# Front convolution: input projection as one product a chunk, depthwise 3x3 as nine multiply-adds on VectorE

## The chip, the cores and the metric

The kernel runs on one core of a Trainium2 chip. It is written in Bass: each engine has its own instruction stream, and the streams meet only at semaphores that the program names. TensorE multiplies, ScalarE applies activation functions, VectorE and GpSimd work elementwise, and SyncE issues DMA transfers. The metric is device time in microseconds of one launch. The kernel before took 8756.42 us, the median of three runs (8751.63 to 8762.56).

## The reference, cut to what matters

The input is four images of 64 x 64 tokens with 128 channels. A convolution block is followed by attention and a mixture of experts; only the front of the convolution block is touched here. It computes, per image:

```
left, right = split(x, 2)                         # 64 channels each
right = silu(bn(right @ cv1_w.T))
xz = right @ in_proj_w.T                          # 64 -> 256
xh, z = split(xz, 2)                              # 128 channels each
xh = depthwise_conv3x3(xh, dw_w) + dw_b           # one 3x3 filter a channel, zero padded
xh = silu(xh)                                     # goes to a state scan in 4 directions
gate = silu(z)
l = silu(bn(left @ cv2_w.T)); l = bn(l)
l = relu(bn(conv3x3(l, c1_w)))                    # 64 -> 64, dense
l = relu(bn(conv3x3(l, c2_w)))                    # 64 -> 64, dense
l = relu(l @ c3_w.T + c3_b)
```

The four directions of the scan are the 4096 positions of `xh` by rows, by columns, and each of these reversed.

## The kernel before

Stages run one after the other with a barrier between them: `prepare` (weights, and products of weights), `conv_front`, `state_scan`, `conv_back`, `attention`, `experts`. `conv_front` keeps channels on the 128 partitions and works on one image at a time, in 8 chunks of 512 positions (`CHUNKS`, `BANK`; a chunk is 8 rows of 64). Everything is float32. An image passes through two loops.

- The input loop. TensorE transposes the image's tokens into `ps_tr` (L305), VectorE copies them to `x_ch` (L386). TensorE then makes the 1x1 product of both halves into `ps_in` (L310), ScalarE applies silu into `act_in` (L348, two buffers), and VectorE writes the result into padded images with one border position on each side: `pad_l` from the left half (L392) and `pad_r` from the right half (L395).
- The main loop. Steps g = 0 to 10, of which c1 has chunk g, c2 chunk g-2 and c3 chunk g-3. For chunk g TensorE folds the input projection and the depthwise filter into six products of the padded right half (`taps` holds the projection weights times the filter taps; two taps share a product because `pad_r` holds the image twice, shifted by a row) into `ps_xh`, then one product for the gate (L319), then six products of conv c1 interleaved with six of conv c2 (L295), then c3 (L338). `product` on L295 is the helper of `ps_xh`, c1 and c2, so the trace puts them all on that line. ScalarE empties each of these: silu of `ps_xh` into `dirs[0]` (L355), silu of the gate (L359), relu of c1 twice into `pad2` (L362), relu of c2 (L369), relu of c3 (L375).

There is one PSUM buffer for each of `ps_xh`, `ps_gate`, `ps_c1`, `ps_c2`, `ps_c3`, so a product waits until ScalarE has emptied the one before. After chunk 7 VectorE makes the other three directions out of `dirs[0]` (L399 to L403). These copies stand ahead of the next image's copies (L386) in VectorE's stream. SyncE stores, in the order of its own stream, gate chunks, left chunks and the four directions (2 MB each), and loads the next image in 8 parts right after this image's transposes. `gate_sb` and `left_sb` have two buffers, each with its own semaphore for the store. The state scan starts when all of these stores have landed.

Of the kernel before, what the change touches and what calls it, by code (L numbers as in the profile page):

```python
# [22 lines left out]
ALU = mybir.AluOpType  # L23
# [4 lines left out]
P = 128  # L28
# [10 lines left out]
PRODUCTS = 6  # L39

# [12 lines left out]
class Columns:  # L53
# [16 lines left out]
    ("xh", P), ("gate", P), ("dw", PRODUCTS * P), ("dw_b", 1),  # L70
# [20 lines left out]
    ("taps", PRODUCTS * P), ("dt", DIRS * P), ("neg_a", DIRS * STATES), ("cv_out", P),  # L91
# [9 lines left out]
def prepare(nc, weights, constants, constants16, w, c, c16, d, bias16):  # L101

    with ExitStack() as ctx:
        sb = lambda name, shape, dt=F32: ctx.enter_context(nc.sbuf_tensor(name, shape, dt))
        sem = lambda name: ctx.enter_context(nc.semaphore(name))
# [38 lines left out]
        def _(dve):  # L144
            dve.wait_ge(loaded, 48)

            for t in range(PRODUCTS):
                nc.vector.tensor_tensor(DERIVED.of(d, "taps")[:, t * P:(t + 1) * P], WEIGHTS.of(w, "xh"),
                                        WEIGHTS.of(w, "dw")[:, t * P:(t + 1) * P], ALU.mult)

# [5 lines left out]
            for k in range(DIRS):  # L156
# [32 lines left out]
                                           op0=ALU.mult, op1=ALU.mult)  # L189

# [16 lines left out]
def conv_front(nc, x, w, c, d, scan_in, gate, left):  # L207


    with ExitStack() as ctx:  # L210
# [8 lines left out]
        pad_l, pad_r, pad2 = (sb(n, [P, PAD, PAD]) for n in ("pad_l", "pad_r", "pad2"))  # L219
# [10 lines left out]
        xh_done, xh_silu, gate_done, gate_silu = sem("xh_done"), sem("xh_silu"), sem("gate_done"), sem("gate_silu")  # L230
# [4 lines left out]
        block = ctx.enter_context(nc.Block())  # L235

# [7 lines left out]
        LOW, HIGH = slice(0, HALF), slice(HALF, P)  # L244
# [5 lines left out]
        def _(sp):  # L250
# [5 lines left out]
            with sp.Fori(0, IMAGES) as b:  # L256

                sp.wait_ge(transposed, b * CHUNKS + CHUNKS)
                load_x((b + 1) % IMAGES)
                for g in range(CHUNKS + 3):  # L260
                    if g < CHUNKS:
                        sp.wait_ge(gate_silu, b * CHUNKS + g + 1)
                        sp.dma_start(gate[b, :, g * BANK:(g + 1) * BANK], gate_sb[:, g % 2, :]).then_inc(gate_stored[g % 2], 16)
                    if g == CHUNKS:
                        sp.dma_start(scan_in[b, 0], dirs[0][:, :].rearrange("p (c t) -> p c t", t=STEP)).then_inc(dirs_stored, 16)
                    if g > CHUNKS:
                        k = g - CHUNKS
# [15 lines left out]
        def _(pool):  # L283
            for tile in (pad_l, pad_r, pad2, conv2):
# [3 lines left out]
        def _(pe):  # L288
            in1x1, gate_w, c3 = WEIGHTS.of(w, "in1x1"), WEIGHTS.of(w, "gate"), WEIGHTS.of(w, "c3")
            taps, c1, c2 = DERIVED.of(d, "taps"), WEIGHTS.of(w, "c1"), WEIGHTS.of(w, "c2")  # L290
# [8 lines left out]
            with pe.Fori(0, IMAGES) as b:  # L299
# [7 lines left out]
                for g in range(CHUNKS):  # L307
                    pe.wait_ge(x_copied, first + g + 1)
                    pe.wait_ge(in_silu, first + g)
                    nc.tensor.matmul(ps_in[:, :], in1x1, x_ch[:, g * BANK:(g + 1) * BANK], start=True, stop=True).then_inc(in_done, 1)  # L310
# [1685 lines left out]
```

## Time and profile before

| | us |
|---|---|
| median of three runs | 8756.42 |
| the profiled execution | 8769.88 |
| its span, first to last instruction | 8767.9 |
| DMA of the last direction issued (L275), image 3 | 592.78 |
| first DMA of the scan (L469) | 604.23 |

The span and the trace come from the profiled execution, which is 13.5 us slower than the median. `conv_front` with `prepare` is the first 604 us of the span, 6.9% of it. The instruction trace gives each instruction's start, length and the idle time of its engine before it, with what ended that idle time. A float32 product of 128 x 512 shows as two MATMUL records, so six products are "x12".

### The profile page before, as it was taken

What the parts mean: (1) busy time and instruction counts of PE and PEld (TensorE: products, weight loads), DVE (VectorE), ACT (ScalarE), POOL (GpSimd) and SP (SyncE); (2) the same over time, 40 slices, a digit from 0 to 9 for tenths busy, and PEclk for the clock granted to TensorE, in tenths of its full rate; (3) what the DMA queues carried; (4) which work ended last, traced back from release to release, by engine and by line L of the source; (5) the groups of instructions that cost most, each with busy time, mean ns of one, the idle gap of its engine ahead of it and who ended that gap; (6) DMA issues with size and microseconds to landing.
All of it is one profiled execution on the core that took longest, in us unless ns stands there. A gap on an engine that the chain in (4) does not pass through costs nothing. (4 is left out here: it accounts for less than half of the span.)

```text
span 8767.9 us, 142458 instructions
## 1 busy us (share of the span) xinstructions
PE 6836.0 (78%) x41552; PEld 2540.4 (29%) x41584; DVE 7065.1 (81%) x6838; ACT 5092.2 (58%) x7567; POOL 3680.1 (42%) x1881
## 2 busy tenths in 40 slices
PE   7977777777777777777655498989898988889777
PEld 2322222222222222222222222222222222222344
DVE  2129999999999999999755687878787877878688
ACT  2335555555555555555444277767776767777522
POOL 0018888888888888888600000000000000000166
PEclk9989999999999999999877699999999999999999
DMA  3234444444444444444455301010101011110122
GB/s 102 73 138 162 165 168 167 168 166 159 166 169 169 167 166 161 166 168 165 163 189 191 103 19 32 16 36 13 38 12 36 12 39 20 30 33 18 34 67 68
DMA packets 381056, 906.54 MB, mean 103 GB/s; under 512 B 65594, under 2 KB 154554, under 8 KB 377802
## 3 DMA queue, kind: packets, MB, share of 16 engines
q1 hardware_dynamic: 380636, 900.85, 31.4%
q8 instruction: 274, 4.49, 0.2%
q14 instruction: 146, 1.20, 0.0%
HBM read 747.68 MB, written 152.99 MB: 103 GB/s over the span
## 5 line engine op out<-in xcount | busy, mean ns | idle before, releaser
L1554 DVE TENSOR_REDUCE at_top<-at_ring 128x2 f32<-128x1024 f32 (+2 forms) x2384 | 2608.1, 1129 | 460.1 <-PE at_ring L1374 237.3
L1499 ACT ACTIVATE at_weights<-at_ring,d 128x1024 f32<-128x1024 f32 (+3 forms) x2304 | 2340.7, 1041 | 824.8 <-PE at_ring L1397 461.2
L733 POOL TENSOR_TENSOR ss_drive<-ss_b_sb,ss_dx 128x1024 f32<-128x1024 f32 x1028 | 2409.3, 2356 | 409.5 <-DVE ss_h L827 364.7
L827 DVE TENSOR_TENSOR_SCAN ss_h<-ss_ps_decay,ss_carry,ss_drive 128x1024 f32<-128x1024 f32 x1025 | 2403.8, 2345 | 64.9 <-POOL ss_drive L733 60.2
L654 ACT ACTIVATE ss_ps_decay<-ss_delta,d 128x512 f32 (+1 forms) x2053 | 1399.5, 682 | 1378.8 <-DVE ss_h L827 1378.8
L539 PE MATMUL ss_ps_y<-ss_hc,c 128*128 128x512 f32 x4104 | 1993.0, 606 | 136.9 <-POOL ss_bc L782 136.9
L1547 POOL TENSOR_TENSOR at_o_out<-at_o_sb,at_inverse 128x512 f32<-128x512 f32 x64 | 81.3, 1271 | 3840.1 <-DMA at_inverse<-shares 3840.1
L1446 PE MATMUL at_ps_o<-at_weights,at_v_sb 128*32 128x256 f32 (+2 forms) x16896 | 1393.9, 402 | 14.1 <-ACT at_weights L1499 12.5
L836 DVE TENSOR_TENSOR ss_hc<-ss_h,ss_ps_c 128x1024 f32<-128x1024 f32 x1025 | 1251.5, 1221 | 89.1 <-PE ss_ps_c L529 51.2
L529 PE MATMUL ss_ps_c<-ss_bc,c 96*128 (+1 forms) x2052 | 636.2, 392 | 783.8 <-DVE ss_hc L836 763.0
L1384 PE MATMUL at_ring<-at_k_sb,at_q_sb 48*128 48x512 f16 (+3 forms) x4768 | 915.8, 382 | 275.1 <-ACT at_weights L1499 153.1
L1397 PE MATMUL at_ring<-at_q_sb,at_k_sb 51*128 51x512 f16 (+3 forms) x4612 | 877.3, 377 | 207.8 <-DVE at_top L1554 179.5
L539 PEld LDWEIGHTS ss_ps_y<-ss_hc,c 128*128 128x128 f32 x4104 | 787.1, 193 | 825.1 <-issue 529.9
L529 PEld LDWEIGHTS ss_ps_c<-ss_bc,c 96*128 96x128 bf16 x2052 | 137.0, 99 | 1613.4 <-DVE ss_hc L836 1455.7
L1397 PEld LDWEIGHTS at_ring<-at_q_sb,at_k_sb 51*128 51x128 f16 x4612 | 222.7, 93 | 1170.9 <-DVE at_top L1554 596.2
L1446 PEld LDWEIGHTS at_ps_o<-at_weights,at_v_sb 128*32 128x32 f32 x16896 | 336.4, 109 | 524.0 <-issue 455.6
L1384 PEld LDWEIGHTS at_ring<-at_k_sb,at_q_sb 48*128 48x128 f16 x4768 | 234.4, 95 | 650.3 <-ACT at_weights L1499 461.9
L1715 PE MATMUL ex_ps_e<-w,ex_xn_ch 128*128 128x512 f32 x512 | 264.7, 598 | 53.7 <-DVE ex_product L1859 52.0
L1374 PE MATMUL at_ring<-c 64*128 64x128 bf16 x4232 | 302.2, 223 | 0.0
L399 DVE COPY cf_dir<-cf_dir 128x4096 f32<-128x4096 f32 x4 | 15.2, 3798 | 354.6 <-ACT cf_dir L355 354.6
L1770 POOL TENSOR_TENSOR ex_half<-ex_product 128x512 f32<-128x512 f32 x128 | 161.9, 1265 | 183.9 <-DVE ex_product L1859 183.9
L784 POOL MEMSET ss_carry<- 128x32 f32 x1 | 0.1, 125 | 569.2 <-POOLq L210 569.2
(195 smaller groups left out, 6208.9 us busy)
## 6 DMA issues: line engine op xcount, KB each, us to landing
ss_b_sb<-b_rows SPq DMA_DIRECT2D x1032, 512.0 KB, 3.7
cb_y<-scan_out SPq DMA_DIRECT2D x20, 2048.0 KB, 10.3
ss_x_in<-scan_in SPq DMA_DIRECT2D x66, 512.0 KB, 5.8
scan_in<-cf_dir SPq DMA_DIRECT2D x16, 2048.0 KB, 6.9
scan_out<-ss_y_sb SPq DMA_DIRECT2D x64, 512.0 KB, 5.8
ex_att<-attended SPq DMA_DIRECT2D x68, 256.0 KB, 2.8
values<-cb_v_sb SPq DMA_DIRECT2D x64, 256.0 KB, 2.2
at_v_sb<-values SPq DMA_DIRECT2D x8, 2048.0 KB, 17.6
```

The source lines that it names most:

```text
L529: last = nc.tensor.matmul(ps_c[:, i * BANK:(i + 1) * BANK], select[:, n * P:(n + 1) * P], bc[:, ds(half(q) + i * BANK, BANK)], start=True, ...
L539: nc.tensor.matmul(ps_y[:, bank(i)], ident, hc[:, n % 2, bank(i)], start=False, stop=(n == STATES - 1)).then_inc(summed, 1)
L654: nc.scalar.activation(ps_decay[:, at:at + BANK], delta[:, ds(half(q) + i * BANK, BANK)], ACT.Exp, scale=neg_a[:, ds(direction(q) * STATES ...
L733: nc.gpsimd.tensor_tensor(drive[:, n % RING, :], b_sb[:, n % RING, :], dx[:, ds(half(q), STEP)], ALU.mult).then_inc(driven, 1)
L827: nc.vector.tensor_tensor_scan(h[:, n % 2, :], decay_of(n), drive[:, n % RING, :], initial=carry[:, ds(((q % SCAN_CHUNKS + SCAN_CHUNKS - 1 ...
L836: nc.vector.tensor_tensor(hc[:, n % 2, :], h[:, n % 2, :], ps_c[:, :], ALU.mult).then_inc(multiplied, 1)
L1374: last = nc.tensor.matmul(outs[e], ident16[half][rows], mask[half][rows], start=False, stop=half == 1)
L1384: last = nc.tensor.matmul(outs[e], q_sb[rows, j, p, t * P:(t + 1) * P], k_sb[rows, r, p, kk * BANK:kk * BANK + width], start=True, stop=no ...
L1397: last = nc.tensor.matmul(outs[e], k_sb[rows, r, p, y * P:(y + 1) * P], q_sb[rows, i, p, off:BANK], start=True, stop=not diag)
L1446: last = nc.tensor.matmul(ps_o[h * SLOT:(h + 1) * SLOT, first:end], v_sb[:, r, y, h * SLOT:(h + 1) * SLOT], weights[:, x % 2, h // 2, h % ...
L1499: nc.scalar.activation(weights[:, x % 2, p, :, off:BANK], ring[place][:, :].rearrange("p (e q) -> p e q", q=BANK)[:, :, off:BANK], ACT.Exp ...
L1554: nc.vector.reduce_max(top[:, :, p, t, kk], ring[slot][:, :].rearrange("p (e q) -> p e q", q=BANK)[:, :, 0:width], AX.X).then_inc(maxed, 1)
```

## The change

The depthwise filter leaves TensorE. TensorE now makes one product for the projection (`xh_w`) and one for the gate in the input loop, straight from `act_in`. ScalarE copies the projection into a padded image `pad_x`, and VectorE applies the nine taps: one multiply and eight multiply-adds, on a pair of chunks at a time (18 instructions of 128 x 512 a pair, 72 an image), into `mixed` (two pairs of buffers). ScalarE's silu from `mixed` to `dirs[0]` (128 x 1024 a pair) stands in the main loop at g = 3, 5, 7 and 9. `pad_r` and its copies go, and so does the product of taps in `prepare`, which gains a barrier behind it. The weights shrink by 759 columns.

```diff
-    ("xh", P), ("gate", P), ("dw", PRODUCTS * P), ("dw_b", 1),
+    ("xh", P), ("gate", P), ("dw", TAPS), ("dw_b", 1),
...
-            for t in range(PRODUCTS):
-                nc.vector.tensor_tensor(DERIVED.of(d, "taps")[:, t * P:(t + 1) * P], WEIGHTS.of(w, "xh"),
-                                        WEIGHTS.of(w, "dw")[:, t * P:(t + 1) * P], ALU.mult)
...
+    nc.clear_and_free_semaphores([loaded, products, exp_done, chain])
+    nc.all_engine_barrier()
...
+        mixed = sb("mixed", [P, 4, BANK])
...
+                for g in range(CHUNKS):
+                    sp.wait_ge(gate_silu, b * CHUNKS + g + 1)
+                    sp.dma_start(gate[b, :, g * BANK:(g + 1) * BANK], gate_sb[:, g % 2, :]).then_inc(gate_stored[g % 2], 16)
+                for h in range(CHUNKS):
+                    sp.wait_ge(c3_relu, b * CHUNKS + h + 1)
+                    sp.dma_start(left[b, :, h * BANK:(h + 1) * BANK], left_sb[0:HALF, h % 2, :]).then_inc(left_stored[h % 2], 16)
+                    if h == CHUNKS - 2:
+                        sp.wait_ge(xh_silu, b * CHUNKS + CHUNKS)
                         sp.dma_start(scan_in[b, 0], dirs[0][:, :].rearrange("p (c t) -> p c t", t=STEP)).then_inc(dirs_stored, 16)
+                for k in range(1, DIRS):
+                    sp.wait_ge(turned, b * (DIRS - 1) + k)
+                    sp.dma_start(scan_in[b, k], dirs[k][:, :].rearrange("p (c t) -> p c t", t=STEP)).then_inc(dirs_stored, 16)
...
+                for g in range(CHUNKS + 1):
+                    if g < CHUNKS:
+                        pe.wait_ge(x_copied, first + g + 1)
+                        pe.wait_ge(in_silu, first + g)
+                        nc.tensor.matmul(ps_in[:, :], in1x1, x_ch[:, g * BANK:(g + 1) * BANK], start=True, stop=True).then_inc(in_done, 1)
+                    if g:
+                        h = g - 1
+                        pe.wait_ge(in_silu, first + h + 1)
+                        pe.wait_ge(xh_copied, first + h)
+                        nc.tensor.matmul(ps_xh[:, :], xh_w, act_in[:, h % 2, :], start=True, stop=True).then_inc(xh_done, 1)
+                        pe.wait_ge(gate_silu, first + h)
+                        nc.tensor.matmul(ps_gate[:, :], gate_w, act_in[:, h % 2, :], start=True, stop=True).then_inc(gate_done, 1)
                 for g in range(CHUNKS + 3):
                     if g < CHUNKS:
                         pe.wait_ge(padded, first + min(g + 2, CHUNKS))
-                        pe.wait_ge(xh_silu, first + g)
-                        for t in range(PRODUCTS):
-                            last = product(ps_xh[:, :], pad_r, g, taps, P, t)
-                        last.then_inc(xh_done, 1)
-                        pe.wait_ge(gate_silu, first + g)
-                        nc.tensor.matmul(ps_gate[:, :], gate_w, window(pad_r, g, 1, 1), start=True, stop=True).then_inc(gate_done, 1)
                         pe.wait_ge(c1_relu, first + g)
...
+                    if g:
+                        h = g - 1
+                        act.wait_ge(xh_done, first + h + 1)
+                        nc.scalar.activation(inner(pad_x, h, ALL), rows_of(ps_xh[:, :]), ACT.Copy).then_inc(xh_copied, 1)
+                        act.wait_ge(gate_done, first + h + 1)
+                        act.wait_ge(gate_stored[h % 2], (b * (CHUNKS // 2) + h // 2) * 16)
+                        nc.scalar.activation(gate_sb[:, h % 2, :], ps_gate[:, :], ACT.Silu).then_inc(gate_silu, 1)
...
+                        if h % 2:
+                            act.wait_ge(tapped, (b * (CHUNKS // 2) + h // 2 + 1) * PAIR_TAPS)
+                            if h == 1:
+                                act.wait_ge(dirs_stored, b * DIRS * 16)
+                            nc.scalar.activation(dirs[0][:, (h - 1) * BANK:(h + 1) * BANK], mixed[:, h // 2 % 2 * 2:h // 2 % 2 * 2 + 2, :], ACT.Silu,
+                                                 bias=WEIGHTS.of(w, "dw_b")).then_inc(xh_silu, 2)
...
+            def depthwise(b, g):
+
+                pair = b * (CHUNKS // 2) + g // 2
+                dve.wait_ge(xh_copied, b * CHUNKS + min(g + 3, CHUNKS))
+                dve.wait_ge(xh_silu, b * CHUNKS + max(g - 2, 0))
+                for t in range(TAPS):
+                    for i in range(2):
+                        out = rows_of(mixed[:, g // 2 % 2 * 2 + i, :])
+                        near = window(pad_x, g + i, t // 3, t % 3)
+                        if t == 0:
+                            nc.vector.tensor_scalar(out, near, taps[:, 0:1], None, ALU.mult).then_inc(tapped, 1)
+                        else:
+                            dve.wait_ge(tapped, pair * PAIR_TAPS + 2 * t + i - 1)
+                            nc.vector.scalar_tensor_tensor(out=out, in0=near, scalar=taps[:, t:t + 1], in1=out,
+                                                           op0=ALU.mult, op1=ALU.add).then_inc(tapped, 1)
...
-                    for part, higher in ((LOW, 1), (HIGH, 0)):
-                        last = nc.vector.tensor_copy(inner(pad_r, g, part, higher), rows_of(act_in[HIGH, g % 2, :]))
                     last.then_inc(padded, 1)
+                for g in range(0, CHUNKS, 2):
+                    depthwise(b, g)
```

On TensorE, the end of the input loop and the first three steps of the main loop of an image; before:

```order
L310 MATMUL cf_ps_in<-cf_x_ch,w 128x512
L295 MATMUL cf_ps_xh<-cf_pad_r,d 128x512 x6
L319 MATMUL cf_ps_gate<-cf_pad_r,w 128x512
L295 MATMUL cf_ps_c1<-cf_pad_l,w 64x512 x6
L295 MATMUL cf_ps_xh<-cf_pad_r,d 128x512 x6
L319 MATMUL cf_ps_gate<-cf_pad_r,w 128x512
L295 MATMUL cf_ps_c1<-cf_pad_l,w 64x512 x6
```

and with the change:

```order
L309 MATMUL cf_ps_in<-cf_x_ch,w 128x512
L314 MATMUL cf_ps_xh<-cf_act_in,w 128x512
L316 MATMUL cf_ps_gate<-cf_act_in,w 128x512
L314 MATMUL cf_ps_xh<-cf_act_in,w 128x512
L316 MATMUL cf_ps_gate<-cf_act_in,w 128x512
L293 MATMUL cf_ps_c1<-cf_pad_l,w 64x512 x13
```

The seven products that stood between two chunks of c1 are gone; the chunks of c1 (six products each, and the first of the third chunk) now follow one another.

On VectorE, the end of an image; before, with the last chunk's writes into the padded images first:

```order
L392 TENSOR_SCALAR cf_pad_l<-cf_act_in,w 64x8x64 x2
L395 COPY cf_pad_r<-cf_act_in 64x8x64 x2
L399 COPY cf_dir1<-cf_dir0 128x4096
L401 COPY cf_dir2<-cf_dir0 128x4096
```

and with the change, where the row of `cf_pad_l` holds all eight chunks:

```order
L418 TENSOR_SCALAR cf_pad_l<-cf_act_in,w 64x8x64 x16
L401 TENSOR_SCALAR cf_mixed<-cf_pad_x,w 128x512 x2
L403 ISA
L404 SCALAR_TENSOR_TENSOR cf_mixed<-cf_pad_x,w,cf_mixed 128x512
L403 REGISTER_ALU
L404 SCALAR_TENSOR_TENSOR cf_mixed<-cf_pad_x,w,cf_mixed 128x512
...
L404 SCALAR_TENSOR_TENSOR cf_mixed<-cf_pad_x,w,cf_mixed 128x512
L425 REGISTER_ALU
L426 COPY cf_dir1<-cf_dir0 128x4096
L428 COPY cf_dir2<-cf_dir0 128x4096
```

The 72 multiply-adds of an image stand between the last write to `pad_l` and the turns.

On ScalarE, the last steps of the main loop; before:

```order
L355 ACTIVATE cf_dir0<-cf_ps_xh,w 128x512
L359 ACTIVATE cf_gate_sb<-cf_ps_gate 128x512
L362 ACTIVATE cf_pad2<-cf_ps_c1,d,w 64x8x64 x2
L369 ACTIVATE cf_conv2<-cf_ps_c2,d,w 64x512
L375 ACTIVATE cf_left_sb<-cf_ps_c3,w 64x512
L369 ACTIVATE cf_conv2<-cf_ps_c2,d,w 64x512
L375 ACTIVATE cf_left_sb<-cf_ps_c3,w 64x512
L369 ACTIVATE cf_conv2<-cf_ps_c2,d,w 64x512
L375 ACTIVATE cf_left_sb<-cf_ps_c3,w 64x512 x2
```

and with the change:

```order
L365 ACTIVATE cf_pad2<-cf_ps_c1,d,w 64x8x64 x2
L372 ACTIVATE cf_conv2<-cf_ps_c2,d,w 64x512
L375 REGISTER_ALU
L378 ACTIVATE cf_dir0<-cf_mixed,w 128x1024
L384 ACTIVATE cf_left_sb<-cf_ps_c3,w 64x512
L372 ACTIVATE cf_conv2<-cf_ps_c2,d,w 64x512
L384 ACTIVATE cf_left_sb<-cf_ps_c3,w 64x512
L372 ACTIVATE cf_conv2<-cf_ps_c2,d,w 64x512
L375 ISA
L378 ACTIVATE cf_dir0<-cf_mixed,w 128x1024
L384 ACTIVATE cf_left_sb<-cf_ps_c3,w 64x512 x2
```

The last piece of `dirs[0]` was written at g = 7 and is now written at g = 9, behind the last relu of c2.

## Rows read from the trace of the kernel before

**Rows 1.** Windows: us, busy us (count) per engine, clock, DMA share, GB/s.
```profile
0.00:600.00 600.00, 512.92 (x1484) 186.38 (x1484) 123.01 (x196) 169.66 (x231) 12.15 (x8) 0.94 0.29 100
```

**Rows 2.** Timeline, TensorE, two chunks of the main loop: start us, us, operation.
```profile
236.07 5.42 PE L295 MATMUL cf_ps_xh<-cf_pad_r,d 128*128 128x512 f32 x12
247.47 1.02 PE L338 MATMUL cf_ps_c<-cf_conv,w 128*64 128x512 f32 x2
248.43 5.42 PE L295 MATMUL cf_ps_xh<-cf_pad_r,d 128*128 128x512 f32 x12
```

**Rows 3.** Timeline, tail of image 0, start of image 1; last row image 3.
```profile
160.42 4.05 PE L295 MATMUL cf_ps_c<-cf_pad,w 128*64 128x512 f32 x9 [1.69 <-ACT cf_conv L369]
166.72 4.05 PE L295 MATMUL cf_ps_c<-cf_pad,w 128*64 128x512 f32 x9 [0.95 <-ACT cf_conv L369]
172.88 0.68 ACT L375 ACTIVATE cf_left_sb<-cf_ps_c,w 64x512 f32<-64x512 f32 x1
173.71 1.04 PE L338 MATMUL cf_ps_c<-cf_conv,w 128*64 128x512 f32 x2 [1.66 <-ACT cf_left_sb L375]
174.69 1.09 PE L305 MATMUL cf_ps_tr<-c,cf_x_tok 128*128 128x128 f32 x8
...
574.31 1.56 ACT L362 ACTIVATE cf_pad<-cf_ps_c,d,w 64x512 f32<-64x512 f32 x2 [4.70 <-PE cf_ps_c L295]
```

**Rows 4.** Timeline, input loops of image 0 and of image 1, TensorE.
```profile
42.08 1.02 PE L310 MATMUL cf_ps_in<-cf_x_ch,w 128*128 128x512 f32 x2
...
180.10 1.02 PE L310 MATMUL cf_ps_in<-cf_x_ch,w 128*128 128x512 f32 x2
182.08 1.10 PE L310 MATMUL cf_ps_in<-cf_x_ch,w 128*128 128x512 f32 x2 [0.96 <-ACT cf_act_in L348]
199.54 7.43 PE L295 MATMUL cf_ps_xh<-cf_pad_r,d 128*128 128x512 f32 x12
```

**Rows 5.** Timeline, VectorE, the turns of image 0 and the copies of image 1.
```profile
152.48 3.81 DVE L399 COPY cf_dir<-cf_dir 128x4096 f32<-128x4096 f32 x1 [88.36 <-ACT cf_dir L355]
158.41 2.28 DVE L403 COPY cf_dir<-cf_dir 128x4096 f32<-128x4096 f32 x1
...
175.38 1.29 DVE L386 COPY cf_x_ch<-cf_ps_tr 128x512 f32<-128x512 f32 x2 [14.69 <-PE cf_ps_tr L305]
```

**Rows 6.** Groups by line and form: count, busy us, mean ns of one, idle before.
```profile
L623 ACT ACTIVATE ss_plus<-ss_small 128x1024 f32<-128x1024 f32 x65 | 67.8, 1043 | 0.0
L1141 DVE SCALAR_TENSOR_TENSOR cb_lo<-cb_ps_q,d,cb_hi 128x512 f16<-128x512 f32 x16 | 12.0, 751 | 54.3 <-ACT cb_hi L1066 54.3
...
L148 DVE TENSOR_TENSOR d<-w 128x128 f32<-128x128 f32 x6 | 1.3, 284 | 13.6 <-DMA c<-constants 13.6
```

**Rows 7.** SyncE's queue by time, and landings of issues in 160:163 and 176:178.
```profile
176.38 1.18 SPq L275 DMA_DIRECT2D scan_in<-cf_dir  x1
180.49 10.61 SPq L253 DMA_DIRECT2D cf_x_tok<-x_in  x8
...
592.78 1.17 SPq L275 DMA_DIRECT2D scan_in<-cf_dir  x1
604.23 0.37 SPq L469 DMA_DIRECT2D ss_x_in<-scan_in  x1
...
scan_in<-cf_dir SPq DMA_DIRECT2D x1, 2048.0 KB, 6.8
...
scan_in<-cf_dir SPq DMA_DIRECT2D x1, 2048.0 KB, 12.2
left_dram<-cf_left_sb SPq DMA_DIRECT2D x1, 128.0 KB, 6.7
```

**Rows 8.** Windows: after image 0's loads, image 1's input loop, later stage.
```profile
50.00:58.00 8.00, 5.84 (x6) 1.50 (x6) 5.72 (x13) 1.65 (x3) 0.00 (x0) 0.51 0.14 42
...
187.00:204.00 17.00, 13.16 (x15) 4.22 (x15) 10.67 (x23) 3.88 (x5) 0.00 (x0) 0.51 0.51 128
...
4500.00:4600.00 100.00, 57.36 (x186) 29.43 (x186) 50.66 (x138) 51.64 (x81) 0.00 (x0) 0.81 0.51 179
```

More of the change, by code:

```diff
@@ L39 @@
 PRODUCTS = 6
+TAPS = 9
 DIRS, STATES, DT_RANK = 4, 16, 4
@@ L283, in _ @@
         def _(pool):
-            for tile in (pad_l, pad_r, pad2, conv2):
+            for tile in (pad_l, pad_x, pad2, conv2):
                 nc.gpsimd.memset(tile[:, :, :], 0.0).then_inc(cleared, 1)
@@ L288, in _ @@
         def _(pe):
-            in1x1, gate_w, c3 = WEIGHTS.of(w, "in1x1"), WEIGHTS.of(w, "gate"), WEIGHTS.of(w, "c3")
-            taps, c1, c2 = DERIVED.of(d, "taps"), WEIGHTS.of(w, "c1"), WEIGHTS.of(w, "c2")
+            in1x1, xh_w, gate_w, c3 = (WEIGHTS.of(w, n) for n in ("in1x1", "xh", "gate", "c3"))
+            c1, c2 = WEIGHTS.of(w, "c1"), WEIGHTS.of(w, "c2")
             ident = CONSTANTS.of(c, "ident")
@@ L306, in _ @@
                     last.then_inc(transposed, 1)
[L307 to L310, printed above, removed]
+                for g in range(CHUNKS + 1):
[10 more added lines that the diff above has]
+                        nc.tensor.matmul(ps_gate[:, :], gate_w, act_in[:, h % 2, :], start=True, stop=True).then_inc(gate_done, 1)
                 for g in range(CHUNKS + 3):
@@ L344, in _ @@
                 first = b * CHUNKS
-                for g in range(CHUNKS):
-                    act.wait_ge(in_done, first + g + 1)
-                    act.wait_ge(padded, first + max(g - 1, 0))
-                    nc.scalar.activation(act_in[:, g % 2, :], ps_in[:, :], ACT.Silu, bias=WEIGHTS.of(w, "in_bias"),
-                                         scale=WEIGHTS.of(w, "in_scale")).then_inc(in_silu, 1)
-                act.wait_ge(dirs_stored, b * DIRS * 16)
+                act.wait_ge(tapped, b * (CHUNKS // 2) * PAIR_TAPS)
+                for g in range(CHUNKS + 1):
+                    if g < CHUNKS:
+                        act.wait_ge(in_done, first + g + 1)
+                        act.wait_ge(padded, first + max(g - 1, 0))
+                        act.wait_ge(gate_done, first + max(g - 1, 0))
+                        nc.scalar.activation(act_in[:, g % 2, :], ps_in[:, :], ACT.Silu, bias=WEIGHTS.of(w, "in_bias"),
+                                             scale=WEIGHTS.of(w, "in_scale")).then_inc(in_silu, 1)
+                    if g:
[5 more added lines that the diff above has]
+                        nc.scalar.activation(gate_sb[:, h % 2, :], ps_gate[:, :], ACT.Silu).then_inc(gate_silu, 1)
                 act.wait_ge(c2_done, first)
@@ L387, in _ @@
                 dve.wait_ge(c1_done, first)
-                dve.wait_ge(gate_done, first)
                 for g in range(CHUNKS):
```

44 lines of the change are left out of this document (13 added, 31 removed).

## The prediction

> **What bounds the kernel now.** I read the windows by stage first: the front is 600 of 8768 us, and in it TensorE is busy 513 us, VectorE 123 and ScalarE 170 [rows 1]. Then the timeline of a main-loop chunk: the six products of `ps_xh` take 5.42 us, the next chunk's begin 12.36 us after (248.43 - 236.07), and between them lie the gate, c1 with c2, and c3, without a gap worth naming [rows 2]. Twelve matmul records run in about 5.16 us, one product in 0.86. So TensorE sets the end of the main loop, and ScalarE's relus cost nothing there because the products of `ps_xh` cover them. The tail shows what they cost uncovered: c2 alone repeats every 6.30 us (166.72 - 160.42), which is 5.16 of products and a wait for one relu [rows 3]. From the step at 160.42 to the next image's transposes it is 14.27 us [rows 3]. The input loop waits for ScalarE instead: two products lie 1.98 us apart, of which 0.96 is waiting, and it lasts 19.4 us (180.10 to 199.54) [rows 4]. An image repeats every 138 us (180.10 - 42.08) [rows 4]. At the end, the last direction's DMA is issued at 592.78 and the scan starts at 604.23 [rows 7].
>
> **The main loop, M = start of c1 of chunk 0.** Six `ps_xh` products and the gate leave every one of 8 chunks: 7 x 0.86 = 6.0 us each, 48 us an image. But c1 has one PSUM buffer, so the relus of c1 now stand open between two steps. A relu pair of c1 takes 1.56 us, so one takes 0.78, and the 6.30 of the tail step holds one [rows 3]. A step with the pair alone is 6.30 + 0.78 = 7.1 (g = 0, 1), with the pair and c2's relu 6.30 + 1.56 = 7.9 (g = 2 to 7); c3 fits inside that wait. The step that stood at 160.42 comes at M + 14.2 + 47.3 = M + 61.5. Behind it come the 14.27 of the old tail and the new silu of 128 x 1024, 1.04 us [rows 6], which sits in the chain ahead of the last relus of c3: transposes may begin at M + 76.8.
>
> **VectorE.** No row has this multiply-add from SBUF to SBUF. Nearest is a scalar_tensor_tensor of 128 x 512 with one operand in PSUM, 0.75 us [rows 6]; less than 512 elements at the rate of the 4096-element copy reversed (2.28 us, so 0.29) it can't be [rows 5]. I take 0.75 with no overlap: 13.5 us a pair, 54 an image. All of it is hidden. Pair 0 and 1 start at M; pair 2 waits for the silu of pair 0 at g = 3 (about M + 31) and is wanted at g = 7 (about M + 61); pair 3 runs from M + 47 to its use at M + 74. That leaves 27 us for 18 instructions; only at 1.5 us apiece does the path feel them. The padding copies that go (L395) were hidden too.
>
> What is late next is the turns. `dirs[0]` used to be complete at g = 7; now the last silu starts when relu c3's row at 172.88 did, M + 61.5 + 12.5 = M + 74.0, and ends at M + 75.0. The three turns take 8.2 us (152.48 to 158.41 + 2.28) [rows 5] and end at M + 83.3. Before, they lay under c2's last steps. In VectorE's stream they stand ahead of the next image's copies, so TensorE makes two chunks of transposes and stops. The first copy comes at M + 83.4 instead of about M + 77.5. From first copy to first input product it was 4.7 us (175.38 to 180.10) [rows 4, 5]; I take 5.1, for TensorE has idled: M + 88.5.
>
> **The input loop.** It now has three products a chunk, 3 x 0.86 = 2.58 us, above ScalarE's chain of 1.98 [rows 4]. Alone it takes 2.0 + 7 x 2.58 and some latency, about 21.5 us. What I think holds it is a store. ScalarE's silu of gate chunk 2 waits until gate chunk 0 has been stored, and in SyncE's stream that store stands behind the eight loads of the next image, whose issue took 10.6 us [rows 7]. Those start after the transposes: M + 88.9 to M + 99.5. The loads in turn share the DMA queue with the directions. The row to look at is a 128 KB store issued just after a direction: 6.7 us to land; and a direction issued close behind another: 12.2 us, against 6.8 alone [rows 7]. So transfers finish about in order, at 6.3 us for 2 MB. Direction 0 goes out at M + 76.5, lands at 83.3; the others are issued as the turns end and land by M + 102; the loads end near M + 108.5; gate chunk 0 lands about M + 109.5. Unhindered, that silu would have run near M + 98. Before, the gate was stored in the main loop, long after all this.
>
> From M + 109.5: the silu, 0.6 and 0.14 of latency, then 12 products (gate 3; input 5 to 7; projection 4 to 7; gate 4 to 7), 10.3 us, and 0.3 at the end. TensorE restarts on a low clock: the same twelve records took 7.43 us after image 1's input loop, whose granted clock was 0.51, against 5.42 [rows 2, 4, 8]. That is 2.0 us. Next M: 122.8 us after the last.
>
> **The clock in the main loop.** New is a wait of two to three microseconds in each step. The tail had waits of 0.95 and 1.69 us [rows 3] and kept full clock into the transposes (eight in 1.09 us); the input loop with 0.96 of every 1.98 us waiting lost it [rows 4, 8]. Between these the trace doesn't decide. Bounds: no fall, or one in each of 10 steps at 2.0 us. I take 2 falls, 4 us an image: period 126.8.
>
> The Trainium skill speaks against this change here. In "TensorE: Matmul & The Clock Gate", section "A second HAM failure mode: psum-queue depth-cycling", it says that short idle stretches between groups of matmuls, as PSUM buffers are cycled, make the clock go back and forth so that throughput suffers. By that rule falls would be many, the third rival below; this trace agrees with it in a later stage, where the clock was 0.81 [rows 8], and disagrees in the tail.
>
> **Start and end.** `prepare` loses six tensor_tensors, 1.3 us [rows 6], and 0.39 MB of weights, about 1.2 us at 6.3 us for 2 MB; the barrier is in no row, between 0 and 2 us, I take 1. So 1.5 us earlier, image 0's input loop starts at 40.6. Its loads met an empty queue: DMA was nearly done by 50 us (share 0.14 after) [rows 8], and its silu of gate 2 is due at 50.6, so no stall: M0 = 40.6 + 21.5 = 62.1. M3 = 62.1 + 3 x 126.8 = 442.5. After it 4 us of falls, the last direction's landing at 102, and 0.7 to the scan's start: 549.2, against 604.2. That is 55 us less. Everything behind the barrier is unchanged.
>
> The sum is made against the profiled execution, 8769.9, which becomes 8715; the median is 13.5 us lower, so I forecast 8701. Differences under 0.2% (17 us) can't be told from none here.
>
> **The rivals.**
> - No store stall: SyncE's and the queue's backlog is gone before gate 2 wants its buffer, as in image 0. For it: a gate store is small. Against it: the 6.7 us row. The period loses 122.8 - (88.5 + 21.5 + 2.0) = 10.8 us, three times: 8669.
> - The clock falls at each step: 8 more falls an image, 4 x 16 = 64 us back: 8765, no change. For it the row at 0.81, against it the tail.
> - Slower: the clock stays low through the main loop, because its bursts between waits don't bring it back as the long `ps_xh` stretches did. Then 10 steps cost 5.16 more each and c3 0.86 each of 8: 58 us, less the 4 counted, 4 times: 216 back, 8917. It decides from 18 us lost an image (55 + 16, over 4). Against it: one unbroken stretch after image 1's input loop brought the clock back within its 7.43 us.
> - VectorE late: at 1.9 us a multiply-add (waits on `tapped` not hidden behind the other chunk) pairs 2 and 3 take 34 us against 30 and 27; 11 us an image: 8745. Nothing in the rows is that slow.
>
> **How the numbers follow.** Forecast 0.50, its own range 8680 to 8722; no stall 0.18; many falls 0.15; low clock 0.08; VectorE late 0.04; unforeseen 0.05. The range takes the no-stall case with no falls (8669 - 16 = 8653) and ends near the many-falls case: 8655 to 8762. Faster: 0.50 + 0.18 + half of many falls and of the last two = 0.80. Same 0.10, slower 0.10.
>
> **What would show it.** Right: c1 steps 7.1 and 7.9 us apart; VectorE idle ahead of pairs 2 and 3 until ScalarE's silu; x_ch copies starting with the end of the third turn; in images 1 to 3 ScalarE's third gate silu waiting for a DMA some 10 us, in image 0 not. Wrong: if granted clock in the main loop is well under 1, if the multiply-adds stand 1.5 us apart, or if the gate store lands before the loads do.

## The result and the profile after

The changed kernel takes 8697.24 us (median of 4 executions, 8687.43 to 8711.89) against 8754.03 for the kernel before: ratio 0.9931, interval 0.9918 to 0.9944, so 49 to 72 us less. A second set of executions gave 8695.5 us and 0.9939. The forecast was 8701.

First the windows by stage, as in [rows 1]: the front up to the scan's first product, and all that follows.

```profile
0.00:537.00 537.00, 369.91 (x1165) 143.98 (x1165) 278.12 (x414) 186.42 (x252) 12.27 (x9) 0.91 0.33 114
537.00:8710.00 8173.00, 6322.00 (x40100) 2355.18 (x40100) 6943.48 (x6642) 4922.27 (x7331) 3667.98 (x1872) 0.94 0.31 103
```

The front went from 607.6 us (the scan's first product in the first profile) to 536.9. TensorE's busy time in it fell by 143 us to 370, VectorE's rose by 155 to 278. The shortening is half of what TensorE lost. The timeline of TensorE in image 0 shows where the rest went; the last brackets hold the wait ahead of an instruction and what ended it.

```profile
69.55 5.34 PE L293 MATMUL cf_ps_c<-cf_pad_l,w 128*64 128x512 f32 x12 [1.80 <-ACT cf_pad L365]
76.59 0.61 PE L293 MATMUL cf_ps_c<-cf_pad_l,w 128*64 128x512 f32 x1 [1.70 <-issue]
84.47 0.61 PE L293 MATMUL cf_ps_c<-cf_pad_l,w 128*64 128x512 f32 x1 [2.51 <-ACT cf_conv L372]
94.04 0.61 PE L293 MATMUL cf_ps_c<-cf_pad_l,w 128*64 128x512 f32 x1 [1.68 <-ACT cf_conv L372]
101.92 0.61 PE L293 MATMUL cf_ps_c<-cf_pad_l,w 128*64 128x512 f32 x1 [1.69 <-ACT cf_conv L372]
...
131.84 4.05 PE L293 MATMUL cf_ps_c<-cf_pad,w 128*64 128x512 f32 x9 [0.95 <-ACT cf_conv L372]
140.01 1.56 PE L338 MATMUL cf_ps_c<-cf_conv,w 128*64 128x512 f32 x2 [2.84 <-ACT cf_left_sb L384]
148.04 2.38 PE L303 MATMUL cf_ps_tr<-c,cf_x_tok 128*128 128x128 f32 x9 [4.57 <-DVE cf_x_ch L413]
```

With M (the start of c1 of chunk 0) at 62.4, the steps stand 7.04 and 7.88 us apart (69.55 to 76.59 to 84.47), each begun after a wait, which the trace puts down to ScalarE's relus (at 76.59 it names no releaser). One is longer, 9.57 us (84.47 to 94.04): the clock. The same stretch in a second profile of the same kernel, e0_again below, has the same wait of 2.51 us and a step of 7.88 us; under its two rows stand the windows of both, this profile's first, where the granted clock is the third number from the end.

```profile
84.73 0.61 PE L293 MATMUL cf_ps_c<-cf_pad_l,w 128*64 128x512 f32 x1 [2.51 <-ACT cf_conv L372]
92.61 0.61 PE L293 MATMUL cf_ps_c<-cf_pad_l,w 128*64 128x512 f32 x1 [1.69 <-ACT cf_conv L372]
...
84.00:97.00 13.00, 10.85 (x40) 4.00 (x42) 1.83 (x4) 4.47 (x6) 0.00 (x0) 0.87 0.00 0
84.00:97.00 13.00, 10.59 (x48) 4.08 (x50) 3.26 (x6) 4.74 (x6) 0.00 (x0) 1.00 0.04 10
```

At the end of the image TensorE waits 4.57 us for VectorE to copy what it has transposed; before, it was VectorE's copy that waited for TensorE [rows 5]. VectorE and SyncE's queue at the end of image 1 (M = 185.9):

```profile
244.48 1.41 DVE L404 SCALAR_TENSOR_TENSOR cf_mixed<-cf_pad_x,w,cf_mixed 128x512 f32<-128x512 f32 x2
262.76 3.68 DVE L426 COPY cf_dir<-cf_dir 128x4096 f32<-128x4096 f32 x1 [16.88 <-ACT cf_dir L378]
266.37 2.28 DVE L428 COPY cf_dir<-cf_dir 128x4096 f32<-128x4096 f32 x1
268.57 2.28 DVE L430 COPY cf_dir<-cf_dir 128x4096 f32<-128x4096 f32 x1
270.77 1.28 DVE L413 COPY cf_x_ch<-cf_ps_tr 128x512 f32<-128x512 f32 x2
```

The multiply-adds are done at 245.9; VectorE then waits 16.88 us for the last silu, turns three directions, and only then copies the next image.

```profile
264.18 0.44 SPq L270 DMA_DIRECT2D scan_in<-cf_dir  x1
...
267.08 4.46 SPq L273 DMA_DIRECT2D scan_in<-cf_dir  x3
277.39 12.86 SPq L255 DMA_DIRECT2D cf_x_tok<-x_in  x8
290.50 19.82 SPq L264 DMA_DIRECT2D gate_dram<-cf_gate_sb  x8
```

Issuing the eight x loads takes 12.86 us here; the first gate store goes out at 290.50, although its data were ready at 282.5. The view of ScalarE beside it:

```profile
281.92 0.60 ACT L359 ACTIVATE cf_gate_sb<-cf_ps_gate 128x512 f32<-128x512 f32 x1 [0.34 <-PE cf_ps_gate L316]
...
286.13 0.60 ACT L356 ACTIVATE cf_pad_x<-cf_ps_xh 128x512 f32<-128x512 f32 x1
295.44 0.60 ACT L359 ACTIVATE cf_gate_sb<-cf_ps_gate 128x512 f32<-128x512 f32 x1 [8.71 <-DMA gate_dram<-cf_gate_sb]
```

That is the store stall of the prediction, 8.71 us; all of it in the list of waits:

```profile
DVE cf_mixed L401 <- ACT cf_dir L378: 63.0, 8, 11.5
ACT cf_gate_sb L359 <- DMA gate_dram<-cf_gate_sb: 27.0, 4, 8.8
```

### The profile page after: what moved, and what is told of

Its sections match the earlier page's. It is cut to its first block and busy times, and to the rows that moved or that the text cites. A ratio compares the mean times of both kernels' runs of the same rounds, so it can differ in the third digit from the quotient of the medians.

```text
span 8710.1 us, 142413 instructions
## 1 busy us (share of the span) xinstructions
PE 6691.9 (77%) x41264; PEld 2499.2 (29%) x41264; DVE 7221.6 (83%) x7056; ACT 5108.7 (59%) x7583; POOL 3680.2 (42%) x1881
## 5 line engine op out<-in xcount | busy, mean ns | idle before, releaser
L1473 PE MATMUL at_ps_o<-at_weights,at_v_sb 128*32 128x256 f32 (+2 forms) x16896 | 1392.1, 402 | 13.3 <-ACT at_weights L1526 12.5
L863 DVE TENSOR_TENSOR ss_hc<-ss_h,ss_ps_c 128x1024 f32<-128x1024 f32 x1025 | 1252.2, 1222 | 90.8 <-PE ss_ps_c L556 52.9
L1401 PEld LDWEIGHTS at_ring<-c 64*128 64x128 bf16 x4232 | 205.4, 99 | 66.8 <-issue 10.9
L293 PE MATMUL cf_ps_c<-cf_pad_l,w 128*64 128x512 f32 x384 | 177.6, 614 | 51.0 <-ACT cf_conv L372 37.0
```

The lines of the kernel that those rows point to most:

```text
L863: nc.vector.tensor_tensor(hc[:, n % 2, :], h[:, n % 2, :], ps_c[:, :], ALU.mult).then_inc(multiplied, 1)
L1401: last = nc.tensor.matmul(outs[e], ident16[half][rows], mask[half][rows], start=False, stop=half == 1)
L1473: last = nc.tensor.matmul(ps_o[h * SLOT:(h + 1) * SLOT, first:end], v_sb[:, r, y, h * SLOT:(h + 1) * SLOT], weights[:, x % 2, h // 2, h % ...
```

## The experiments

Each is an edit of the changed kernel. The median is compared with runs of the kernel before on the same chip, and a few microseconds don't show in it: the stages behind the front, with the same instructions in every kernel, took between 8145 and 8178 us in 14 profiled executions. So the main measure is the start of the scan's first product, "front" below; in two executions of the changed kernel it was 536.9 and 534.9, 535.9 in the mean. The column "falls" counts in how many of the four images the clock fell behind the wait of 2.51 us, to be seen in a step of 9.4 to 9.6 us in place of 7.88; a fall costs 1.7 us, and the profile of the section above has four.

| run | front, us | falls | median, us | ratio to before, interval |
|---|---|---|---|---|
| e0_again | 534.9 | 3 | 8695.5 | 0.9939 (0.9922 to 0.9955) |
| e1_eight_gate_buffers | 505.2 | 4 | 8670.31 | 0.9904 (0.9887 to 0.9920) |
| e2_x_after_gate | 503.2 | 2 | 8661.75 | 0.9899 (0.9882 to 0.9915) |
| e3_early_silu | 532.5 | 3 | 8688.96 | 0.9929 (0.9912 to 0.9945) |
| e4_one_tap | 535.8 | 4 | 8701.57 | 0.9926 (0.9907 to 0.9945) |
| e5_taps_13 | 534.9 | 3 | 8694.02 | 0.9926 (0.9910 to 0.9943) |
| e6_taps_17 | 580.3 | 3 | 8738.4 | 0.9976 (0.9966 to 0.9985) |
| e7_filler | 528.0 | 0 | 8683.55 | 0.9914 (0.9897 to 0.9930) |
| e8_before_again | 602.6 | - | 8749.88 | one execution |
| e9_lag_three | 470.4 | 0 | 8630.56 | 0.9854 (0.9837 to 0.9872) |
| e10_silu_and_buffers | 479.1 | 2 | 8638.24 | 0.9865 (0.9847 to 0.9882) |
| e11_all | 421.2 | 0 | 8582.49 | 0.9796 (0.9778 to 0.9814) |

**Both kernels once more** (e0_again, e8_before_again, nothing edited).

> The changed kernel once more, unaltered, as the measure beside the others. Its front reached the scan's first product at 536.9 us of its profile against 607.6 before, 70.7 less, but the whole is only 57 us shorter. Either the 13 us are chance in one profiled execution of the later stages (then a second profile has its attention stage, 3355.9 us, near the 3348.0 of before, and the time falls nearer 8685), or the later stages really take longer behind the earlier start (then attention is again near 3356 and the time 8697 within 10).

> The kernel before once more, unaltered, for a second profile beside the first. The front was 70.7 us shorter in the profile of the changed kernel, its median time only 57 to 60 us less. If the missing 11 to 14 us are chance in one profiled execution, the front of this one is not 607.6 but nearer 595, or its later stages are longer than in the first profile (8160.3 us from the scan's first product to the end). If they are real, this one again has a front of 606 to 609 and later stages of about 8150, shorter than the 8151 to 8178 of the changed kernels.

The front repeats within 5 us, 607.6 and 602.6 before, 536.9 and 534.9 after: 69 us between the means. Of the 2 us between the two after, 1.7 is one fall less. The later stages don't: 8160.3 and 8145.3 before, 8173.2 and 8150.8 after, of which attention makes 6.2 of 15.0 us before (3348.0 and 3341.8) and 14.7 of 22.4 after (3355.9 and 3341.2). The 11 to 14 us that the medians lack lie inside that spread and inside the interval of 49 to 72; nothing shows that they are given back for a reason.

**What the gate store's stall is worth.** Eight buffers for the gate (chunks 2 to 5 in `mixed`, 6 and 7 in `left_sb`):

```diff
-                        act.wait_ge(gate_stored[h % 2], (b * (CHUNKS // 2) + h // 2) * 16)
-                        nc.scalar.activation(gate_sb[:, h % 2, :], ps_gate[:, :], ACT.Silu).then_inc(gate_silu, 1)
+                        if h < 2:
+                            act.wait_ge(gate_stored[h], b * (CHUNKS // 2) * 16)
+                        if h >= 6:
+                            act.wait_ge(left_stored[h % 2], b * (CHUNKS // 2) * 16)
+                        nc.scalar.activation(gate_of(h), ps_gate[:, :], ACT.Silu).then_inc(gate_silu, 1)
...
+                for i in range(2):
+                    dve.wait_ge(gate_stored[i], (b + 1) * (CHUNKS // 2) * 16)
                 for g in range(0, CHUNKS, 2):
                     depthwise(b, g)
```

> The gate's eight chunks of an image get eight buffers (two of gate_sb, four of mixed, two of left_sb, which all lie free in the input loop), so ScalarE never waits for a gate store there; VectorE's first multiply-adds wait for those stores instead. Theory, the stall is a price of its own on the path: the 27.0 us in 4 waits go, the input loops of images 1 to 3 take 21.5 us, the scan's first product comes at 508 to 512 instead of 536.9, time 8668 to 8673. Rival, something is late behind it (the multiply-adds that now wait for the stores, or the same bytes later on): the period stays at 123 us and the time within 10 us of the changed kernel.

and, with two buffers as in the change, the x loads behind the gate stores:

```diff
-                sp.wait_ge(transposed, b * CHUNKS + CHUNKS)
-                load_x((b + 1) % IMAGES)
                 for g in range(CHUNKS):
                     sp.wait_ge(gate_silu, b * CHUNKS + g + 1)
                     sp.dma_start(gate[b, :, g * BANK:(g + 1) * BANK], gate_sb[:, g % 2, :]).then_inc(gate_stored[g % 2], 16)
+                sp.wait_ge(transposed, b * CHUNKS + CHUNKS)
+                load_x((b + 1) % IMAGES)
```

> SyncE issues the next image's x loads after the eight gate stores instead of ahead of them. Theory, the first gate store is late because 2 MB of x and their 12.9 us of issuing stand ahead of it, while the directions' 8 MB are done soon after it is issued: the stall of 8.7 us falls to under 2 in images 1 to 3, scan's first product at 511 to 518, time 8671 to 8680. Rival, the directions alone hold the store back: the stall stays at 6 us or more, and the time within 10 us of the changed kernel's.

Both theories hold, and both fronts come out below what was expected: 30.7 and 32.7 us below 535.9. e2 had 1.5 falls fewer than the mean of the changed kernel, 2.6 us of its 32.7. Between images with the same number of falls, an image takes 9.8 to 10.4 us less (from the row behind the 2.51 us to that of the next image, without a fall: 121.52 us in e0_again, 111.38 in e2). That is more than the 8.3 to 8.8 us of one stall, because the stall is followed by TensorE's restart at low clock: the granted clock is 0.51 from 294 to 301 us in the changed kernel, and 1.00 from 156 to 175 us in e1 and from 154 to 174 in e2, where the same products run without a stall. In e2 the wait is nearly gone, by the view of that line's instructions:

```profile
  DMA gate_dram<-cf_gate_sb: 3.1, 3
```

and SyncE's queue shows why: the gate stores go out as their data come, and the x loads, issued when the directions have left the queue, take 5.73 us to issue.

```profile
156.99 17.75 SPq L262 DMA_DIRECT2D gate_dram<-cf_gate_sb  x8
174.98 5.73 SPq L255 DMA_DIRECT2D cf_x_tok<-x_in  x8
```

So the directions alone don't hold the store back. What did was 2 MB of x ahead of it in one queue.

**What the late turns are worth.** The silu of the last pair goes one step forward in ScalarE's stream:

```diff
-                        if h % 2:
-                            act.wait_ge(tapped, (b * (CHUNKS // 2) + h // 2 + 1) * PAIR_TAPS)
+                        if h in (1, 3, 5, 6):
+                            p = (1, 3, 5, 6).index(h)
+                            act.wait_ge(tapped, (b * (CHUNKS // 2) + p + 1) * PAIR_TAPS)
```

> ScalarE's silu of the last pair of multiply-adds stands one step earlier in its stream, behind c2's relu of chunk 6 instead of chunk 7, 6.3 us before; the multiply-adds were done by then. Theory, the turns on VectorE hold the next image's transposes (4.57 us of TensorE waiting after the second chunk): the first input product comes 4.6 to 5 us earlier in each image, and the directions' DMA too; four images give 18 to 22 us, time 8675 to 8680. Rival, the DMA of the directions and the gate store's stall take up what the turns give back: the stall grows by as much, and the time is within 8 us of the changed kernel's.

The theory fell and its rival stands: 3.4 us less than 535.9, and 2.4 less than e0_again, which has as many falls. ScalarE at the start of image 1:

```profile
145.30 0.78 ACT L351 ACTIVATE cf_act_in<-cf_ps_in,w 128x512 f32<-128x512 f32 x1 [4.92 <-PE cf_ps_in L309]
...
169.16 0.60 ACT L359 ACTIVATE cf_gate_sb<-cf_ps_gate 128x512 f32<-128x512 f32 x1 [15.20 <-DMA gate_dram<-cf_gate_sb]
```

e0_again, which like e3 had no fall in image 0, has 153.15 and 170.52 there, the stall 8.70. The input loop starts 7.9 us earlier and its third gate silu 1.4; the stall grows to 15.20. The x loads, asked for at 145.12 in place of 152.49, take 18.81 us to issue in place of 12.77: the queue is full of directions and empties at its own pace, mostly 419 to 423 GB/s by the DMA view of 130 to 180 us in 40 slices:

```profile
GB/s 0 0 72 33 0 0 49 354 429 423 419 262 397 419 419 423 426 419 419 423 419 423 419 311 256 338 290 290 290 298 359 41 161 49 70 139 0 0 208 2
```

The same edit with eight gate buffers:

> The earlier last silu together with the eight gate buffers. Alone, the first gave 4 us and the second 32. Theory, the earlier turns do bring the first input product 8 us forward, and only the gate store's stall took that back: with no stall both count, 8 us in three images and 3 at the end more than the buffers alone, first product of the scan at 476 to 482, time about 8643. Rival, the DMA that both share takes it back in another place (the directions, the x loads): within 8 us of the buffers alone, 497 to 505 and about 8665.

479.1 against 505.2 for the buffers alone. The first input product of image 1 is at 144.25 instead of 152.97, 8.7 us earlier, of which 1.7 is a fall that e10 doesn't have in image 0. Over three images the periods are 26.0 us shorter: 3.4 are two falls fewer, 22.6 the edit, 7.4 to 7.7 us an image. The same edit is worth 2 to 3 us or about 23, by what is late next.

**Whether VectorE is hidden.** Three kernels change the list of taps; the one with 17 passes:

```diff
-        PAIR_TAPS = 2 * TAPS
+        TAP_LIST = [0] + [t for t in range(1, TAPS) for _ in range(2 if t <= 8 else 1)]
+        PAIR_TAPS = 2 * len(TAP_LIST)
...
-                for t in range(TAPS):
+                for u, t in enumerate(TAP_LIST):
```

(13 passes with `t <= 4`; e4_one_tap has `PAIR_TAPS = 2` and `for t in range(1)`.)

> Eight of the nine taps are left out, so the output is not the reference's: 0.9 us of VectorE a pair instead of 11.5. Theory, VectorE's multiply-adds are hidden as forecast: first product of the scan within 3 us of the 535 to 537 of the changed kernel, time within 10 us of 8695. Rival, they are on the path or slow something that shares with them: the front gets shorter by more than 5 us an image, 20 us or more in all.

> Four of the eight multiply-adds with a mixed operand are applied twice (not the reference's sum), 13 in place of 9 passes, so a pair costs 0.8 + 24 x 0.66 = 16.7 us instead of 11.4. Both accounts of the slack say nothing happens: four pairs one after another from M - 1.6 end at M + 65.2, before ScalarE wants the last at M + 75.6. First product of the scan 534 to 538, time within 10 us of 8695. If it moves by 5 us or more an image, the slack was read wrongly.

> All eight multiply-adds are applied twice (not the reference's sum), 17 passes, a pair 22.0 us, which is 1.22 us for each of the 18 instructions of the changed kernel. By the prediction's threshold (1.5 us apiece before the path feels it) nothing happens. Rival, which I now hold: that threshold looked at pair 3 alone; the four pairs follow one another, so the last ends at M - 1.6 + 4 x 22.0 = M + 86.4 where ScalarE wants it at M + 75.6. That is 10.8 us an image, all of it handed on through the turns: first product of the scan at 575 to 583, time about 8738.

With four falls, one tap and nine give 535.8 and 536.9; with three, 13 and nine give 534.9 and 534.9. With 17 it is 580.3, 44 us more or 11.1 an image, and in e6 ScalarE has a wait that the changed kernel doesn't have:

```profile
ACT cf_dir L379 <- DVE cf_mixed L405: 42.7, 7, 12.7
```

So the multiply-adds are hidden, but the room ends between 16.7 and 22.0 us a pair, where the chain of four pairs puts it (19.3), and not at 1.5 us an instruction (27 a pair).

**Whether the relus set the step.** One more product a step:

```diff
+                    if g < CHUNKS:
+                        for t in range(1):
+                            nc.tensor.matmul(ps_in[:, :], in1x1, x_ch[:, g * BANK:(g + 1) * BANK], start=True, stop=True)
                     if g >= 3:
                         pe.wait_ge(c2_relu, first + g - 2)
```

> One more product of in1x1 with a chunk of x_ch is issued behind the c1 and c2 products of each of the eight steps, into ps_in, where nobody reads it: 0.86 us of TensorE in the 1.7 to 2.5 us in which it waits for ScalarE's relus. Theory, the step is set by the relus and TensorE has that room: the steps stay at 7.1 and 7.9 us, and the front does not get longer; the one fall of the clock in a main loop, which came behind the one wait of 2.51 us, goes with it, 1.7 us an image, so the scan's first product comes at 528 to 535. Rival, TensorE is the bound of the step: 8 x 0.86 us an image more, 27 us in all, and the first product at 562 or later.

```profile
76.55 0.61 PE L293 MATMUL cf_ps_c<-cf_pad_l,w 128*64 128x512 f32 x1 [0.65 <-issue]
84.44 0.61 PE L293 MATMUL cf_ps_c<-cf_pad_l,w 128*64 128x512 f32 x1 [1.46 <-ACT cf_conv L375]
92.32 0.61 PE L293 MATMUL cf_ps_c<-cf_pad_l,w 128*64 128x512 f32 x1 [0.45 <-ACT cf_conv L375]
100.20 0.61 PE L293 MATMUL cf_ps_c<-cf_pad_l,w 128*64 128x512 f32 x1 [0.45 <-ACT cf_conv L375]
```

The steps stay 7.88 us apart with 0.86 us more work in each, and the step behind 84.44 is 7.88 too. Work that nobody reads makes the front 7 to 9 us shorter; the three or four falls that went are 5.1 to 6.8 of them. The granted clock is 1.00 in all four main loops (62 to 138 us in the first). One main loop without a fall would prove little, for the changed kernel has them too; none in four, against 28 in 36 where the wait is 2.51 us (nine profiles), is clear.

Two PSUM buffers each, and c2 one step later behind c1:

```diff
-                            last1 = product(ps_c1[LOW, :], pad_l, g, c1, HALF, t)
-                        if 2 <= g < CHUNKS + 2:
-                            last2 = product(ps_c2[HIGH, :], pad2, g - 2, c2, HALF, t)
+                            last1 = product((ps_c1, ps_xh)[g % 2][LOW, :], pad_l, g, c1, HALF, t)
+                        if 3 <= g < CHUNKS + 3:
+                            last2 = product((ps_c2, ps_gate)[(g - 3) % 2][HIGH, :], pad2, g - 3, c2, HALF, t)
```

(with the waits and relus to match, each count one chunk back).

> c1 and c2 get a second PSUM buffer each (the banks of ps_xh and ps_gate, free in the main loop), and c2 and c3 run one step later behind c1, so no relu stands between two steps. Theory, the relus' latency through one buffer is what the steps of 7.1 and 7.9 us hold above TensorE's own work: they become 5.2 us (c1 alone) and 6.0 us (with c3), the last silu starts at M + 63 instead of M + 75.6, 12.6 us an image earlier, and the fall of the clock goes: first product of the scan at 480 to 487, time 8635 to 8650. Rival, the steps are held by something else that both kernels share (the multiply-adds, the stores of the left half): they stay at 7 us or more, and the front gets shorter by less than 15 us.

```profile
67.69 1.57 ACT L368 ACTIVATE cf_pad<-cf_ps_c,d,w 64x512 f32<-64x512 f32 x2 [4.76 <-PE cf_ps_c L293]
72.78 1.56 ACT L368 ACTIVATE cf_pad<-cf_ps_xh,d,w 64x512 f32<-64x512 f32 x2 [3.52 <-PE cf_ps_xh L293]
...
100.24 1.56 ACT L368 ACTIVATE cf_pad<-cf_ps_c,d,w 64x512 f32<-64x512 f32 x2 [2.93 <-PE cf_ps_c L293]
...
106.25 1.56 ACT L368 ACTIVATE cf_pad<-cf_ps_xh,d,w 64x512 f32<-64x512 f32 x2 [1.76 <-PE cf_ps_xh L293]
...
110.60 0.77 ACT L375 ACTIVATE cf_conv<-cf_ps_gate,d,w 64x512 f32<-64x512 f32 x1 [1.28 <-PE cf_ps_gate L293]
...
115.75 0.77 ACT L375 ACTIVATE cf_conv<-cf_ps_c,d,w 64x512 f32<-64x512 f32 x1 [2.49 <-PE cf_ps_c L293]
...
121.70 1.15 ACT L381 ACTIVATE cf_dir<-cf_mixed,w 128x1024 f32<-128x1024 f32 x1
```

The relus come 5.1 us apart with c1 alone and 6.01 with c2 and c3 (100.24 to 106.25). The last silu starts at M + 59.5 instead of M + 75.6, and four times that 16.1 is 64 of the 65.5 us, 6 of them the falls. The edit does two things at once, the second buffers and the later c2; no run tells them apart. I had expected M + 63: steps of c2 alone with c3 take 5.15 us (110.60 to 115.75), not 6.0, for c3 writes the other half of the columns and runs beside it.

**All together** (e9, e1, e3, e2).

> All together: two buffers each for c1 and c2 with c2 and c3 one step later, the earlier last silu, eight gate buffers, the x loads issued behind the gate stores. If the prices are separate, an image takes 56.8 + 17 us to the next input loop and 22 to 24 there, about 98 us instead of 123: first product of the scan at 443 to 452, time 8600 to 8615. Rival, the next thing is late: the 13 MB that an image moves take some 31 us at the 420 GB/s seen behind the turns, and VectorE has 70 us of work in an image; if either is met, an image stays at 105 us or more and the first product at 475 or later.

```profile
122.07 1.04 PE L344 MATMUL cf_ps_c<-cf_conv,w 128*64 128x512 f32 x2 [1.66 <-ACT cf_left_sb L396]
...
130.12 1.02 PE L312 MATMUL cf_ps_in<-cf_x_ch,w 128*128 128x512 f32 x2
...
60.00:158.00 98.00, 93.00 (x306) 35.44 (x307) 70.74 (x106) 47.85 (x65) 0.00 (x0) 1.00 0.44 153
```

The first input products stand at 130.12, 221.35 and 311.75, about 90.8 us an image instead of 123, below the 98 expected, and the front of 421.2 is below its 443 to 452: the main loop is shorter, as in e9, and the clock stays at 1.00 through the stretch shown, in which TensorE is busy 93 of 98 us. Neither the queue nor VectorE (70.7 us) is met. The 114.7 us of front are less than e9's 65.5 and e10's 56.8 together, 122.3; 2.6 of those are falls counted twice, the rest is open. At 8582.49 us this version is 1.9 to 2.2% faster than the kernel before on the same chip, and its median lies 115 us below that of the changed kernel.

## Why the prediction was right, and where its terms were off

The forecast was 8701, the median is 8697.24, and the likeliest case came about: faster, with the store stall. By its steps:

- **Main loop.** Right. Steps forecast 7.1 and 7.9, measured 7.04 and 7.88; M0 forecast 62.1, measured 62.4. e7 and e9 show that the relus behind a single PSUM buffer set the step.
- **Turns late.** Right in kind. First copy forecast at M + 83.4, measured M + 84.9 (270.77 - 185.86), of which 1.7 is the clock's fall in the main loop; without it the forecast is 0.2 too late. The first input product came at M + 91.1 instead of M + 88.5; the copies took 6.2 us to it and not 5.1, with the granted clock at 0.64 from 140 to 154 us.
- **Store stall.** Right in mechanism and place: none to speak of in image 0, then 8.3 to 8.8 us; the silu came at M + 109.6 where the forecast said M + 109.5. "Unhindered near M + 98" was 3 us too early, so the stall is 8.7 and not 11.5. The rival without it forecast 10.8 us an image less; e1 and e2, image by image, gained 9.8 to 10.4. One part of the reasoning was off: with x loads that land near M + 108.5 I put the delay in the transfers. More of it is the time that SyncE took to issue the eight loads, 12.86 us behind the directions against 5.73 in e2, where the directions had gone: the first store's data were ready at 282.5, it was issued 8.0 us later and let the silu go 4.9 us after that.
- **Clock in the main loop.** The mis-sized term: "I take 2 falls, 4 us an image". The clock did fall at two places, but only one has a price. Behind the one wait of 2.51 us (g = 3, where c2's relu is awaited and no c3 fills the gap) the step takes 1.7 us more, in all four images of the first profile and in three of e0_again. Over the nine profiles that have this wait it happened 28 times in 36, and what decides between a fall and none stays open. Behind the waits of 1.68 to 1.81 us it never happened, in some 250 steps of the same profiles. The second place is the last c3, behind a wait of 2.84 us for the relu that now stands behind the new silu: its two records take 1.56 to 1.94 us against 1.04 before, behind 1.66 [rows 3]. That one is free, for TensorE then waits for the turns, and its transposes go on 8.0 us after c3 began with such a fall or without. The 4 us were also added on top of M + 109.5, while the measured M + 109.6 has the fall in it; in e0_again's image 0, without one, that silu came at M + 107.9.
- **The period and the end.** The period was to be 126.8; the starts of c1 (62.4, 185.86, 309.10, 432.13) give 123.2, and 121.5 without a fall, where the sum had 122.8. Three periods are 10.7 us less. From M3 to the scan's first DMA it was to be 4 + 102 + 0.7 = 106.7 us; it took 101.4 (432.13 to 533.48). So the scan began at 533.5, 15.7 us ahead of the forecast 549.2. (549.2 is the time of the scan's first DMA, 604.2 before, and not of its first product, which comes 3.3 to 3.5 us later.)
- **The rival of many falls.** The Trainium skill has short idle stretches between groups of matmuls that make the clock go back and forth ("TensorE: Matmul & The Clock Gate", "A second HAM failure mode: psum-queue depth-cycling"). By this case's rows that holds for one gap of a main loop, with a price of 1.7 us, and not at each step as the rival had it.
- **VectorE.** Hidden, as forecast: with VectorE idle ahead of pairs 2 and 3 until ScalarE's silu (eight waits, 63.0 us), e4 and e5 change nothing. The limit "only at 1.5 us apiece does the path feel them" was wrong, though nothing hung on it. It looked at pair 3 alone; from M - 1.6, four pairs in a row must be done by M + 75.6, which is 19.3 us a pair or 1.07 us for each of 18. e6, at 1.22, costs 11 us an image. The rate itself was better than taken: 0.745 us each, but 0.66 from start to start, 11.4 us a pair against 13.5.
- **Behind the front.** "Everything behind the barrier is unchanged" holds within the spread of 33 us that these stages have. That the forecast median was hit within 4 us is in part luck, for two deviations cancel in the profiles that were compared: the front came 15.7 us ahead of the forecast, and the stages behind it took 12.9 us more than in the first profile of before (8173.2 and 8160.3).

What set the store back agrees with the Trainium skill, "DMA: Bandwidth & Descriptors", "Queues, rings and completion order", by which an issuing engine has one ring on each DMA engine and its descriptors are consumed in ring order. It gives no time for it; the 12.5 to 18.8 us of issuing and the gate silu's 8.3 to 15.2 are from these rows.

## What to carry to other kernels

When work leaves the engine that sets the end, ask of every stage what it had been covering: here 143 us left TensorE and 70 came out, the rest being relus behind one PSUM buffer, turns, and a store behind loads in one queue. A wait that ends at a queue's pace swallows whatever is gained ahead of it (2 to 3 us left), so lift it first (about 23 us for the same edit), and the cheapest way may be to issue the urgent small store before the big load that nobody awaits. For slack, follow the whole sequence of jobs on the hiding engine to its last deadline, not the last job alone.

## What was not expected of the hardware

- Steps with idle gaps of 1.7 to 1.8 us between 5.3 to 6.2 us of products kept the granted clock at 1.00 in every image; one gap of 2.51 us in the same loop was followed by a fall to 0.5 that cost 1.7 us, in 28 images of 36 but not in all. Filled down to 1.46 us with unused products it brought none in four images, and the front was 7 to 9 us shorter.
- Issuing a DMA takes longer with much ahead of it in the queue: eight 256 KB loads took 5.73 us of SyncE's time once the directions had gone, and 12.5 to 18.8 us behind their 8 MB.
- Products of 64 columns that write the low and the high half run side by side: the 12 records of c1 alone take 5.34 us (69.55), the 24 of c1 and c2 5.37 (76.50 to 84.40). In e9 a step of c2 with c3 takes 5.15 us, and 6.01 where c1 holds the low half as well.
- Stages of identical instructions differ by up to 33 us in 8150 between executions; the span of the changed stage itself repeated within 5 us (607.6 and 602.6, 536.9 and 534.9), and is the better measure of such a change.
